# Moving a reciprocal deviation and a value projection in a chain of attention layers

### What is the reference?

```python
def attn_layer(x, Wqkv, qs, ksc, Wo):
    q, k, v = jnp.split(x @ Wqkv, 3, -1)
...
    q = l2norm(q) * qs
    k = l2norm(k) * ksc
...
    q = q * cos * scale + rotate_half(q) * sin * scale
    k = k * cos * inv + rotate_half(k) * sin * inv
    out = local_attention(q, k, v)
...
    return out @ Wo

def ffn_layer(x, g, bln, W1, b1, W2, b2):
    mu = x.mean(-1, keepdims=True)
    var = ((x - mu) ** 2).mean(-1, keepdims=True)
    xn = (x - mu) / jnp.sqrt(var + 1e-05) * g + bln
    a, gate = jnp.split(xn @ W1 + b1, 2, -1)
    return a * jax.nn.gelu(gate, approximate=False) @ W2 + b2

for i in range(6):
    x = attn_layer(shift_tokens(x), ...) + x
    x = ffn_layer(shift_tokens(x), ...) + x
```

### Which lines change?

POOL computes `f_rstd` of step n between the K norms' power and K's scaling, where it came behind K's scaling. PE projects the second half of the values of step n+1 at the end of step n, right behind the first half and ahead of the scores of step n+1; it came behind those scores and the transpose of `f_hat`. ACT copies that half out right behind the first one, ahead of the feed-forward's affine and of the first exp.

```diff
@@ -1266,7 +1266,6 @@
                 score(n, 0)
                 score(n, 1)
                 ffn_turn_back(n - 1)
-                project_v(n, 1)
                 ffn_up(n - 1, ffn_gate, GATED, gates)
                 ffn_up(n - 1, ffn_x, 0, vals)
                 turn_probs(n)
@@ -1281,6 +1280,7 @@
                 turn_q(n + 1)
                 ffn_turn(n)
                 project_v(n + 1, 0)
+                project_v(n + 1, 1)
 
         @block.scalar
         def _(eng):
@@ -1383,9 +1383,9 @@
             for n in range(-2, STEPS + 1):
                 queries_out(n)
                 values_out(n, 0)
+                values_out(n, 1)
                 affine(n - 1)
                 exp(n, 0)
-                values_out(n, 1)
                 exp(n, 1)
                 probs_out(n)
                 square(n + 2, K)
@@ -1632,8 +1632,8 @@
                     tables_of(n // TILES + 1, n % TILES)
                 rotate(n + 2, K)
                 reciprocal_norms(n + 2, K)
+                reciprocal_deviation(n)
                 scale_to_one(n + 2, K)
-                reciprocal_deviation(n)
                 reciprocal_norms(n + 2, Q)
```

### What does the profiler show before the change?

One profiled execution on the slowest core, in us unless ns is written; L12 is line 12 of the kernel. 1 busy time (PEld: TensorE's weight loads), 2 busy tenths in 40 slices (PEclk: granted clock), 3 DMA queues, 4 the chain that ended last, 5 costly groups with the idle time before them and its releaser, 6 DMA issues.

```text
span 846.6 us, 21892 instructions; the slowest of 8 cores (818.2 to 846.6 us)
## 1 busy us (share of the span) xinstructions
PE 693.4 (82%) x8880; PEld 454.0 (54%) x8880; DVE 577.8 (68%) x1264; ACT 415.0 (49%) x852; POOL 411.9 (49%) x317
## 2 busy tenths in 40 slices
PE   3644869999998478888878887888888889888895
PEld 2311324455454146666666665666666657666674
DVE  5799422456655566788757786877778877777773
ACT  2423533244443364555545554555555554555563
POOL 1142000000000698677766775767777776677720
PEclk9975875599999788999989997999999998999896
DMA  8700000000000111111241115211331224111120
GB/s 267 244 0 0 1 3 0 1 2 0 1 1 1 70 45 51 53 52 52 53 148 50 49 47 167 52 52 52 110 116 52 54 70 156 46 49 46 46 72 15
DMA packets 24580, 49.63 MB, mean 59 GB/s; under 512 B 4832, under 2 KB 8928, under 8 KB 23584
## 3 DMA queue, kind: packets, MB, share of 16 engines
q1 hardware_dynamic: 23520, 47.18, 18.9%
q10 hardware_dynamic: 960, 1.06, 0.4%
HBM read 22.92 MB, written 0.26 MB: 27 GB/s over the span
## 4 chain that ended last, share of the span: by engine, by line
POOL 27%; issue 25%; DVE 13%; PE 2%; POOLq 0%; DVEq 0%; ACT 0%
POOL lay_qka L1597 10%; POOL lay_rn L1588 9%; POOL lay_qkr L1608 4%; DVE lay_top L1439 3%; DVE lay_qks L1426 3%; DVE lay_qkc L1426 3%; DVE lay_probs L1441 2%; POOL lay_f_rstd L1618 2%; POOL lay_cos L1578 1%; POOL lay_sin L1578 1%; PE lay_qk L1118 0%; PE lay_ffn_x L1257 0%; PE lay_ring L1194 0%; PE lay_ring L1220 0%; DVE lay_f_hat L1508 0%
## 5 line engine op out<-in xcount | busy, mean ns | idle before, releaser
L1597 POOL TENSOR_TENSOR lay_qka<-lay_qkc,lay_qks 128x512 f32<-128x512 f32 x96 | 120.0, 1270 | 104.7 <-DVE lay_qks L1426 104.7
L1588 POOL TENSOR_TENSOR lay_rn<-lay_n2c,all_minus_half 128x16 f32<-128x16 f32 x48 | 139.5, 2907 | 36.3 <-DVE lay_n2c L1412 36.3
L1118 PE MATMUL lay_qk<-all_w_qkv,all_x 128*128 128x512 f32 x192 | 96.0, 622 | 6.7 <-DVE lay_qks L1426 5.5
L1608 POOL TENSOR_TENSOR lay_qkr<-lay_qka,lay_rn 128x512 f32<-128x512 f32 x96 | 98.5, 1046 | 1.9
L1294 ACT ACTIVATE lay_sq<-lay_qk 128x512 f32<-128x512 f32 x96 | 57.1, 597 | 67.3 <-PE lay_qk L1118 67.3
L115 POOL TENSOR_TENSOR lay_ln_rstd<-lay_ln_vareps,all_minus_half 128x4 f32<-128x4 f32 x1 | 1.0, 1006 | 158.9 <-DVE lay_ln_vareps L109 158.9
L1331 ACT ACT_TABLE_LOAD x54 | 69.3, 1283 | 1.0
L1426 DVE TENSOR_TENSOR lay_qkc<-lay_qk,lay_cos 128x512 f32<-128x512 f32 x96 | 65.4, 681 | 5.9 <-ACT lay_sq L1294 5.8
L1123 PE MATMUL lay_ring<-all_ident,lay_qkr 128*128 128x128 f32 x384 | 58.2, 287 | 9.5 <-issue 4.4
L1426 DVE TENSOR_TENSOR lay_qks<-lay_qk,lay_sin 128x512 f32<-128x512 f32 x96 | 65.4, 681 | 0.0
L764 PE MATMUL cau_scores<-cau_kT,cau_qT 64*128 64x512 f32 (+3 forms) x128 | 61.4, 565 | 0.8 <-ACT cau_kT L848 0.8
(11 more groups left out here) (212 smaller groups left out, 1376.5 us busy)
## 6 DMA issues: line engine op xcount, KB each, us to landing
lay_val<-lay_v_tok SPq DMA_DIRECT2D x144, 128.0 KB, 2.4
all_w_qkv<-w_qkv SPq DMA_DIRECT2D x6, 1536.0 KB, 9.3
lay_val<-lay_v_tok SPq DMA_DIRECT2D x94, 64.0 KB, 2.0
all_w_o<-w_o SPq DMA_DIRECT2D x6, 512.0 KB, 10.4
all_w_heads<-w_heads SPq DMA_DIRECT2D x1, 2048.0 KB, 13.0
all_w<-w SPq DMA_DIRECT2D x6, 341.0 KB, 9.6
all_w<-w SPq DMA_DIRECT2D x6, 192.0 KB, 10.7
rwkv_w_kvr<-w_kvr SPq DMA_DIRECT2D x1, 768.0 KB, 10.7
```

Source lines behind the costliest of these rows:

```text
L1118: pe.matmul(qk_ps[j][:], x0[:, at:at + P], w_qkv[:, l % 2, c0:c0 + BANK], start=True, stop=True).then_inc(proj[w], 1)
L1588: pool.tensor_tensor(rn[:, w, :], n2c[:, w, :], shared.minus_half[:, 0:HEADS], ALU.pow).then_inc(rnorm[w], 1)
L1597: pool.tensor_tensor(half(qka[:, w, :], j), half(qkc[:, w, :], j), half(qks[:, w, :], j), ALU.add).then_inc(rotated[w], 1)
L1608: pool.tensor_tensor(heads(qkr[:, w, :])[:, :, j * HALF:(j + 1) * HALF], cut(qka[:, w, :], j), rn[:, w, :].unsqueeze(2).to_broadcast([P, H ...
```

### What were the times without the change?

| | |
|---|---|
| time, median of 3 runs | 878.21 us (841.36 to 881.29) |
| time of the profiled execution | 848.38 us |
| its span, slowest core (core 1) | 846.6 us |
| spans of the 8 cores | 818.2 to 846.6 us |
| PE busy | 693.4 us (82%) |
| DVE busy | 577.8 us (68%) |
| ACT busy | 415.0 us (49%) |
| POOL busy | 411.9 us (49%) |
| chain that ended last | POOL 27%, issue 25%, DVE 13%, PE 2% |
| granted TensorE clock, core 1 | 0.891 |

### What was predicted before the run?

No engine is full in the layers; a step is a loop of hand-overs. About 10 us from f_rstd and about 10 us from the values' transfers, about 20 us off 841 to 848 us, gave 823 us, range 802 to 854 us.

### Did it help?

New time over old: 0.9555, so faster.

The changed kernel took 807.27 us (median of 4 runs, 805.42 to 810.19). Runs of the kernel before beside it took 841.36 to 881.29 us. The ratio is 0.9555, with a 95% interval of 0.9466 to 0.9643: 4.5% faster. Timed again in a later set of runs it took 810.47 us against 849.84 us, ratio 0.9552 (0.9475 to 0.9628). Some runs are slower as a whole, on one die or both, at a lower granted clock: the ratios leave them out, the medians and ranges hold all runs.

A forecast was written before the change was run, and what follows sets the result against it.

The forecast's parts named there:

- second term: Stops in the product of probabilities and values, about 13 us in 24 steps: the earlier copy should remove about 10 us.
- first term: Layer steps: DVE's 1.53 us wait for f_rstd goes, less the scores' delay; PE gains 0.4 us, 24 x 0.4 = 10 us.
- way to a slower kernel: Later scores hold the softmax, PE loses 0.3 us a step, transfers are queue-bound: 7 us more, about 851 us.

The follow-up runs named there:

- the late copy: The whole change, but ACT copies the second half of the values out between the two exps again, as before the change: 820.14 us, ratio 0.9784.

### Why was the prediction right in direction and too small in size?

**The main cause.** POOL computed the feed-forward's f_rstd behind K's scaling, and VectorE could not go on to the softmax without it. With that order alone changed, the undisturbed step fell from 21.48 to 19.35 us and the time to 0.9499 of before (804.17 us). With the second value projection moved alone, the step stayed at 21.47 us and the time at 0.9973. The prediction named this wait first and gave 823 us in a range of 802 to 854 us; the kernel took 807.27 us. It expected about 20 us off, half of it from a second term, the values' transfers, that brought little; the ratio 0.9555 is 37 us off 841 us. That the forecast came as near as it did is in part luck: the first term was three times too small and the second several times too large.

**What the wait was worth.** The prediction took the 1.53 us that VectorE stood idle for f_rstd. The move was worth 2.12 us, the 2.05 us of the scaling that f_rstd had stood behind and a little more. The row's wait understated it, because the operation just ahead of it on VectorE, the floor of Q's norms (128x16), was drawn out as well. Rows of the kernel before, core 1:

```profile
619.17 0.30 PE L1230 MATMUL lay_ffn_x<-all_ident,lay_x 128*128 128x128 f32 x1
...
621.39 0.73 DVE L1412 TENSOR_SCALAR lay_n2c<-lay_n 128x16 f32<-128x16 f32 x1
...
622.97 0.42 PE L1166 MATMUL lay_ring<-lay_kT,lay_qT 64*32 64x64 f32 x14 [0.17 <-issue]
...
624.11 0.33 PE L1236 MATMUL lay_ffn_x<-all_ident,lay_f_hat 128*128 128x128 f32 x1 [0.72 <-DVE lay_f_hat L1508]
...
625.14 0.83 PE L1247 MATMUL lay_ffn_gate<-lay_xn,all_w 128*128 128x128 f32 x6
```

The floor started at 621.39 us and ended at 622.12 us, when the first half of POOL's scaling (621.04 us, about 1.04 us) had ended. All 157 such operations of the eight cores that took 0.71 to 0.73 us started inside a scaling and ended 1.07 to 1.09 us after its start. Behind the change the floor takes 0.17 us. 1.53 + 0.73 - 0.17 = 2.09 us. The Trainium skill, page "SBUF — State Buffer", section "SBUF: two separate sides", says of the port pair that VectorE and GpSimd share that it is an "exclusive lock", held for a whole instruction by whichever starts first, for VectorE operations in a two-port mode or with two inputs in SBUF. These rows agree with a lock; whether the floor runs in such a mode no run here shows.

**What the later scores cost.** The prediction charged 1.02 us of the second projection against VectorE and expected 0.5 to 0.8 us net. The charge exists only behind POOL's move: the step is 19.35 us without it and 20.11 us with it, 0.76 us. In the changed kernel VectorE stands 0.67 us for the scores ahead of the softmax maximum (0.66 or 0.67 us in 145 of its 184 steps); with POOL's order alone it doesn't. The charge is less than the projection's 1.02 us: behind the transpose of x1 the scores start 2.16 us later in place of 1.31 us, which is 0.85 us. With POOL's order of before, the projection's move costs nothing, as the longer wait for f_rstd covers it. Net: 2.12 - 0.76 = 1.36 us, and the measured step is 1.37 us shorter.

**The step that failed most in the first term.** The prediction then cut the net to 0.4 us a step, because the feed-forward's products would start 0.3 us later and push the probabilities' transposes. They started earlier. The rows above, and these of the changed kernel, core 3, show it:

```profile
571.82 0.30 PE L1230 MATMUL lay_ffn_x<-all_ident,lay_x 128*128 128x128 f32 x1
...
576.36 0.33 PE L1236 MATMUL lay_ffn_x<-all_ident,lay_f_hat 128*128 128x128 f32 x1
...
577.24 0.93 PE L1247 MATMUL lay_ffn_gate<-lay_xn,all_w 128*128 128x128 f32 x6 [0.55 <-ACT lay_xn L1363]
```

Counted from the transpose of x1, the transpose of f_hat went from 4.94 to 4.54 us, the feed-forward's first products from 5.97 to 5.42 us, and the probabilities' transposes from 8.25 us (at 627.42 us) to 6.88 us (at 578.70 us). PE had itself been idle for f_hat before. The step that the prediction read shows 0.72 us of this, and 1.02 - 0.72 = 0.3 us is the delay that it named, though it doesn't say how it came by it. But that step was untypical: a short stop in its scores (the row with 14 left) had taken part of the wait. In 134 of 181 such waits on the eight cores PE stood 1.18 or 1.19 us. That wait went, the scores came 0.85 us later, and so the transpose of f_hat came 0.4 us earlier; the projection taken out from behind it made another 0.15 us of room. So the term was 24 x 0.4 = 10 us where 23 x 1.37 = 31.5 us were measured.

**The second term, 10 us from the values' transfers, was wrong in its cause.** It read a stop of 1.54 us inside the product of probabilities and values as a wait for the second half of the values. The stop had 44 of 128 products left, while a wait for that half could only stand at 64 left. The stops come at the same places in PE's stream (12, 20, 28, 36 and 44 left) in the kernel before and with the weight loads of the layers from the third on left out; in this last kernel they all are 0.62 to 1.65 us, where before the longest on core 1 were 3.55 and 4.35 us. They sum to 12.5 us on a core before and 11.1 us after the change (means; 9.7 to 14.5 and 9.7 to 13.1 us). So the term's 10 us came to about 1.4 us of stops, and the waits that PE really had for the values' transfers, 2.3 us on a core, went to 0.2 us. With the projection and its copy moved alone, the layers' 23 intervals were 2.7 us shorter (498.6 against 501.3 us) at the same step. In the changed kernel they leave 32.5 - 31.5 = 1 us as the net of all that isn't the shorter step. The earlier values did take away some of the stops (28, 36 and 44 left, about 1.1 us each), while the one at the first weight load grew; why is open. That fixed places in the instruction stream mean that PE was short of instructions is an inference; no run took a fetch away. The Trainium skill, page "Runtime: NRT & Kernel Launch", section "Instruction fetch mechanics", says that instructions come in blocks of 256 by the sequencer's own DMA queue and that crossing a block is mostly hidden; the traces agree in that most steps show no such stop (8 to 10 above 0.5 us on a core before, in 24 steps).

**What the second part of the change does.** It removed real waits: for the values' transfers PE stood 1.6 to 3.3 us on a core before, 4.4 to 16.0 us with POOL's order alone (mean 9.0), and 0 to 0.6 us with both parts. But it pays for this with the 0.76 us a step, 23 x 0.76 = 17.5 us. With both parts the layers took 468.9 and 467.4 us, with POOL's order alone 456.6 and 458.6 us (means of the cores, first f_rstd to last). The mean span of the eight cores was 783.9 to 790.1 us in four runs of POOL's order alone and 793.6 to 798.9 us in four of the change, so on the mean core the second part costs. In the time, which is that of the slowest core, 810.47 against 804.17 us with overlapping intervals, no difference is shown.

**The other side.** The prediction's way to a slower kernel was that the scores and not f_rstd hold the softmax, at 851 us. Behind the change the scores do hold it, by 0.67 us, but only after 2.12 us had been taken out.

### What carries over to other kernels?

A short operation that an in-order engine places behind a long one may hold a loop through several engines: price its move by the long operation that it no longer stands behind, and look at the operation ahead of the visible wait, since that one may be drawn out by the same cause. Before a stop without a releaser is put down to a transfer, count where in the run it stands and compare with the place of the wait in the code; a stop that stands elsewhere isn't that wait. Read a wait's typical length over many steps before it goes into a sum, since a single step may be untypical. Waits of PE and of its weight loads at the same moment are one wait. Two changes made together want one run each: here one of them carried the gain, and the other only became costly because of it.

### What did the runs show of the hardware?

- A VectorE operation of 128x16 that takes 0.17 us took 0.72 to 0.73 us when it started about 0.35 us into a POOL multiplication of 128x512 (the scaling, 1.04 us), and ended with that operation. The profile counts the whole as busy.
- PE stood 0.62 to 1.65 us at fixed places of its stream in the kernel without the later weight loads, and up to 5.43 us (the changed kernel, core 1, at 414.85 us) with a layer's weights of 2.5 MB on the way. In the step around the stop of 3.55 us the granted clock was 0.81 on average, between its levels of 1.2 and 2.4 GHz, after 1.00 in the step before.
- When PE waited for a transfer early in the run of products, the later stop shrank or vanished: PE's idle time ahead of these products was 7.8 us with the late copy and 8.6 us with the early one (means of the cores).
